# The place of the apply matmuls in TensorE's slot: before or after the transposes of the next unit

**Trace summary.** How to read it: one execution, slowest core, us unless ns; L and a number is a source line. 1 busy time by engine, 2 the same in 40 slices (tenths; PEclk the granted TensorE clock), 3 DMA queues, 4 the chain that set the end, 5 groups by cost and what they waited for, 6 DMA issues and landing times. The chain is left out here.

```text
span 960.6 us, 21481 instructions
## 1 busy us (share of the span) xinstructions
PE 857.1 (89%) x6325; PEld 679.1 (71%) x6326; DVE 645.6 (67%) x2185; ACT 602.9 (63%) x1282; POOL 623.3 (65%) x495
## 2 busy tenths in 40 slices
PE   3679888878569999999999999999999699999996
PEld 2557667667446666666666666666665599999996
DVE  4377989998727777777777777777776445555542
ACT  2046555555127877777777777777777466666662
POOL 1135656666569978888787988878882155555553
PEclk9589989899959999999999999999999699999999
DMA  8510111100065455445546354545440000000000
GB/s 281 184 31 23 46 34 43 33 24 24 1 202 178 156 161 185 141 148 167 174 145 199 121 169 156 174 156 179 154 132 2 0 12 22 22 22 23 23 19 33
DMA packets 92112, 96.03 MB, mean 100 GB/s; under 512 B 7772, under 2 KB 85508, under 8 KB 91940
## 3 DMA queue, kind: packets, MB, share of 16 engines
q1 hardware_dynamic: 90020, 91.30, 29.5%
q10 hardware_dynamic: 1728, 3.15, 1.2%
q0 software_dynamic: 320, 1.05, 0.3%
HBM read 87.32 MB, written 4.23 MB: 95 GB/s over the span
## 5 line engine op out<-in xcount | busy, mean ns | idle before, releaser
L1272 POOL TENSOR_TENSOR b_bias<-b_bias,b_mask_sum 128x1024 f32<-128x1024 f32 x128 | 301.5, 2388 | 71.7 <-DMA b_bias<-in_fside_Bx16xSxS 71.3
L1121 ACT ACTIVATE b_prob<-b_prob,b_lowest 128x256 f32<-128x256 f32 x512 | 223.8, 501 | 4.9 <-DVE b_lowest L1207 4.9
L1207 DVE CUSTOM_DVE_ANT_0 b_prob<-ps,b_bias 128x256 f32<-128x256 f32 x512 | 194.0, 420 | 46.8 <-PE ps L1043 40.0
L1043 PEld LDWEIGHTS ps<-ident,b_prob 128*128 128x128 f32 x1024 | 109.6, 141 | 74.0 <-issue 68.4
L1043 PE MATMUL ps<-ident,b_prob 128*128 128x128 f32 x1024 | 157.2, 284 | 0.9 <-ACT b_prob L1121 0.7
L1128 ACT ACTIVATE b_pT<-ps 128x512 f32<-128x512 f32 x160 | 95.7, 598 | 72.7 <-PE ps L1043 72.7
L1027 PE MATMUL ps<-b_k_side,b_q 32*128 32x512 f32 x768 | 125.7, 432 | 0.5 <-DVE b_lowest L1207 0.5
L1027 PEld LDWEIGHTS ps<-b_k_side,b_q 32*128 32x128 f32 x768 | 63.3, 187 | 27.0 <-issue 8.9
L1215 DVE COPY b_pT<-ps 128x512 f32<-128x512 f32 x96 | 65.9, 686 | 21.8 <-PE ps L1043 21.8
L379 PE MATMUL ps<-c_h_part,w_ff 128*128 128x256 f32 x256 | 74.5, 291 | 0.8 <-DVE c_h_part L1437 0.8
L381 PE MATMUL ps<-c_h_part,w_ff 128*128 128x256 f32 x256 | 73.7, 288 | 0.0
(11 more groups left out here) (202 smaller groups left out, 2096.7 us busy)
## 6 DMA issues: line engine op xcount, KB each, us to landing
b_bias<-in_fside_Bx16xSxS SPq DMA_DIRECT2D x64, 1024.0 KB, 5.3
x_lane<-in_x SPq DMA_DIRECT2D x16, 256.0 KB, 2.8
out<-c_rot SPq DMA_DIRECT2D x16, 256.0 KB, 2.1
b_x_rows<-x SPq DMA_DIRECT2D x15, 256.0 KB, 2.4
a_ada<-ada_scratch ACTq DMA_DIRECT2D x12, 256.0 KB, 3.2
b_ff_raw<-in_ff SPq DMA_DIRECT2D x8, 256.0 KB, 5.0
rows<-in_rows SPq DMA_DIRECT2D x1, 1152.0 KB, 12.2
p_w<-in_L_cond_W SPq DMA_DIRECT2D x1, 1024.0 KB, 9.1
```

What stands on the lines that cost most here:

```text
L1043: last = pe.transpose(ps[:, T_BANK + x % 2, j * P:(j + 1) * P], prob[:, x % NP_, j * P:(j + 1) * P], t["ident"][:, :])
L1121: act.activation(prob[:, r, j * S:(j + 1) * S], prob[:, r, j * S:(j + 1) * S], ACT.Exp, bias=lowest[:, r, j:j + 1], scale=-1.0).then_inc(e ...
L1207: dve.tensor_tensor_reduce(prob[:, r, j * S:(j + 1) * S], ps[:, S_BANK + x % 4, j * S:(j + 1) * S], bias[:, g, 2 * p + j, c, :], -1.0, 3.0 ...
L1272: pool.tensor_tensor(bias[:, g, :, c, :], bias[:, g, :, c, :], mask_sum[l][:, c:c + 1, :].to_broadcast([P, GH, S]), ALU.add).then_inc(bias ...
```

**Timings so far.**

- median of three runs: 964.63 us (962.57 to 964.64)
- profiled execution: 962.41 us
- its span, mean granted TensorE clock: 960.6 us, 0.948
- TensorE busy: 857.1 us (89%)
- VectorE busy: 645.6 us (67%)
- ScalarE busy: 602.9 us (63%)
- GpSimd busy: 623.3 us (65%)
- transposes of probabilities (L1043): 1024, 157.2 us, 284 ns each
- scores (L1027): 768, 125.7 us
- apply (L1057): 1024, 68.5 us

**Reference program.**

```python
x = _ln(src) * (1.0 + scale) + shift
q, k, v = (x @ Wq + bq), (x @ Wk + bk), (x @ Wv + bv)      # split into 16 heads
scores = jnp.einsum('bhqd,bhkd->bhqk', q / math.sqrt(HEAD_DIM), k) + attention_bias
scores = jnp.where(src_mask, -jnp.inf, scores)
probs = jax.nn.softmax(scores, axis=-1)
ctx = jnp.einsum('bhqk,bhkd->bhqd', probs, v)
x = x + (ctx @ Wo + bo)
ff = _gelu2((_ln(x) * g2 + beta2) @ W1 + b1) @ W2 + b2
return x + ff
```

**Patch.** In every slot whose number is a multiple of four, TensorE issues the apply of the finished quad ahead of the transposes of unit k+2; before, it came behind them. The scores of such a slot still come first. The instructions, their waits and the other engines' lists are the same.

```diff
                 if k % 2 == 0 and k + SCORES in here:
                     scores(i, k + SCORES)
+                if k % GU == 0 and k - 1 in here:
+                    apply(i, k - 1)
                 if k + TURNS in here:
                     turn(i, k + TURNS)
-                if k % GU == 0 and k - 1 in here:
-                    apply(i, k - 1)
```

**Estimate beforehand.** TensorE was taken to set the pace in the attention stage. From 964.6 us, 29 us lost in slots 0 and 8 less about 6 given back in slots 4 and 12 made 988; it predicted 987 us, range 974 to 997.

**Effect.** The edit cost 3.0% of the run time.

| | before | after |
|---|---|---|
| median | 964.63 us (962.57 to 965.42, 4 runs) | 993.63 us (989.71 to 996.38, 4 runs) |
| profiled execution | 962.41 us | 996.38 us |
| its span | 960.6 us | 994.6 us |

The ratio of the times is 1.0301, with a 95% interval of 1.0262 to 1.0340: the kernel became 29 us slower.

The account below looks back on a forecast made before the run.

Parts of the forecast that it names:

- The loss in slots 0 and 8: Where ScalarE copies unit k+2, its chain to the context copy shifts 1.0 us (slot 8) or 0.8 us (slot 0): 29 us lost.
- The gain in slots 4 and 12: Where VectorE copies unit k+2, earlier context copy and a saved gap give back 16 x 0.2 to 32 x 0.3, about 6 us.
- The sum: Whole kernel: 964.6 us plus 29 lost less 6 given back, 988 us; the stated prediction was 987 us.
- granted clock of 1.00: Attention stage, 600 to 700 us: TensorE busy 97.99 of 100 us at granted clock 1.00.
- The way to the other side: ScalarE's slack absorbs the delay; 0.3 us saved in all 64 quads, about 946 us; faster by over 0.3% given 0.08.

**Why the prediction was right, and where it was short.**

**The main cause.** TensorE waits for ScalarE's context copy, which in half the quads stands behind a copy that the change made late. A batch has 16 slots, one for each unit (two heads and one block of 128 queries), and the change acts in four of them: 0, 4, 8 and 12. The transposes of the probabilities, of unit k+2 in slot k, that now follow the apply there are copied out by ScalarE in slots 0 and 8 and by VectorE in slots 4 and 12. With the apply ahead in slots 0 and 8, ScalarE gets those transposes 1.0 us later, and its list holds their copy, two exponentials and then the context copy that TensorE's turn back (the transposes of the context) needs. TensorE's wait ahead of the turn back grew from 8.6 to 41.3 us in 32 quads. Three runs show the cause. With the apply ahead in slots 0 and 8 alone the kernel took 991.7 us against 965.0. With the whole change and ScalarE's context copy moved to the front of its slot it took 949.4 us against 963.6. With the whole change and the late copy given to VectorE in all quads (ScalarE took over an earlier one) it took 948.4 us.

**The loss in slots 0 and 8.** The prediction put it at 0.8 and 1.0 us per batch, by shifting ScalarE's chain by the length of the apply and taking off the 0.25 us for which ScalarE was busy anyway in slot 0. The stretches from scores to turn back grew by 0.79 and 0.99 us. This term was right.

**The gain in slots 4 and 12.** It was put at 0.2 to 0.3 us a quad, part of it eaten in slot 4 by VectorE's later copy. The stretch from scores to turn back shortened by 0.33 us in both: one change between kinds of matmul is gone (0.17 us), and the turn back follows the transposes directly, where it stood 0.15 us behind them. So slot 4 itself kept its gain. Part of it was lost in slot 8, ahead of the output projection, as 0.20 us more of waiting for the low part b_c, which VectorE makes from ScalarE's high part. VectorE's timeline, first after, from that later copy in slot 4 to b_c, then before, b_c alone:

```profile
670.48 0.69 DVE L1215 COPY b_pT<-ps 128x512 f32<-128x512 f32 x1 [0.74 <-PE ps L1043]
...
672.91 0.68 DVE L1165 TENSOR_TENSOR b_c<-ps,b_c 128x512 fp32r<-128x512 f32 x1
```

```profile
649.08 0.69 DVE L1165 TENSOR_TENSOR b_c<-ps,b_c 128x512 fp32r<-128x512 f32 x1 [0.55 <-ACT b_c L1095]
```

Before, VectorE stood idle for 0.55 us ahead of b_c; after, it worked from the later copy to b_c without a pause. But the high part was ready only at 672.80, 0.1 us ahead of b_c's start, so VectorE's later copy alone explains no more than about half of the 0.20 us. With the apply ahead in slots 4 and 12 alone the kernel took 957.2 us against 963.6, so this half gave 6.4 us where about 6 were forecast. The sign and the size were right, the engine in part, the place was not.

**The sum.** The prediction's terms make 23 us (29 lost less 6 given back), for 987 us. A batch took 30.46 us in place of 28.96, and 16 times 1.50 us are 24 us, so the terms were right as a sum too. Measured were 29 us, 993.6 us, inside the range of 974 to 997 but near its upper end. The prediction left one thing out: it read the granted clock of 1.00 off the kernel before and had no term for a fall. In the profiled execution after the change the clock fell to 0.50 in four spells where the kernel before has 1.00 from 291 us up to its last apply, which cost about 6.5 us: 1.58 and 1.55 us in two of the thirteen batches, which took 32.0 us, and some 3.45 us in the last one, by the 58.03 us from its turn of x to the last apply against 54.58 us in the kernel with the early apply in slots 0 and 8 alone. A further 3.1 us of that execution's 34.0 came before the attention stage (the stage began at 269.9 against 266.8 us), where no code differs; in the other five profiles it began between 266.9 and 268.5 us. So what this pair of profiles has beyond the 24 us is about 10 us, and these two account for it. The medians have 5 us beyond the 24, and what makes these up is open, since only one execution of the changed kernel has a trace and it was the slowest of the four. The count by batches is itself good to 2 or 3 us only: for the kernel with the early apply in slots 0 and 8 alone it gives 29 us, and 26.8 us were measured.

**The way to the other side** (the delayed chain finds slack and only the saved gap stays, 946 us) did not come about as the kernel stood: ScalarE could not run the context copy ahead, because its list had it last. With ScalarE's context copy first in its slot, or with the late copy given to VectorE, the kernel took 949 and 948 us. That this is near 946 us is in part luck: with the context copy first the quads came down by 0.33 to 0.79 us and not by 0.3 us each, and waits ahead of the projections took part of it back.

**What to carry to other kernels.**

Moving an instruction forward on the busiest engine moves something else back, and the list of the engine that consumes the latter decides the outcome. Look for what stands behind the delayed input in that list, above all a short copy that returns to the busiest engine. Producer order and consumer order belong together: in this kernel, with the apply last, ScalarE's context copy belongs behind the transposes' copy, with the apply first it belongs ahead of it, and either mismatch costs time (993.6 and 978.2 us, against 964 and 949 us when they match).

When a change acts in several slots of a cycle, take them apart by who consumes what. Here half of the slots gained 6 us and the other half lost 27 us.

**What the runs showed of the hardware that was not expected.**

TensorE's granted clock fell to half in the middle of the attention stage, in places where the engine had work. Stretches of the kernel after (busy time of each engine, with the granted clock as PEclk):

```profile
core 0: us, PE busy (x) PEld busy (x) DVE busy (x) ACT busy (x) POOL busy (x), PEclk, DMA share, GB/s
320.00:730.00 410.00, 372.03 (x3207) 267.75 (x3209) 283.80 (x1150) 299.64 (x698) 320.95 (x177) 0.99 0.49 153
400.00:410.00 10.00, 8.68 (x65) 6.71 (x64) 4.71 (x20) 6.03 (x15) 7.17 (x4) 0.83 0.46 144
755.00:765.00 10.00, 10.00 (x63) 7.01 (x62) 5.96 (x26) 5.90 (x15) 0.00 (x0) 0.66 0.01 2
```

The spells began near 404, 588, 755 and 772 us and lasted some 3 to 7 us each; within the first, weight loads of the value projection took 0.33 us where they take 0.19 us at full clock (0.50 and 1.00 of the granted clock are 1.2 and 2.4 GHz). Each spell began 1.3 to 2.1 us after the end of a wait of 1.3 us for the context copy, but 27 of the 31 waits of that length were not followed by one. The Trainium skill's page "TensorE: Matmul & The Clock Gate", section "What's actually happening", states that the clock follows how busy the engine has been recently; the place of the four spells fits that, and nothing here goes further. The kernel with the early apply in slots 0 and 8 alone has the same 32 waits of up to 1.3 us and not one such spell in its profile. The kernel that took 978.2 us (the old order on TensorE, ScalarE's context copy first) has one, near 757 us, and it has no wait of 1.3 us ahead of the turn back. The kernels of 948 to 964 us have none between the start of the stage and the last apply; all seven run at 0.50 for parts of its first 30 us. So these waits do not force a fall, and what decides it is left open. Whether such spells spread the runs of the changed kernel over 989.7 to 996.4 us isn't shown either.

A second thing is what a change between kinds of matmul costs. Between TensorE's weight loads stand 0.36 us from the scores to what follows them, 0.41 us from an apply to transposes, 0.17 us from transposes to an apply, and nothing between two sets of transposes (medians over thirteen batches). The old order of a quad (scores, transposes, apply, transposes) has three such changes and the new one (scores, apply, transposes, transposes) two, which saves 0.17 us. With the 0.15 us ahead of the turn back, a quad that waits for nothing takes 2.73 us in place of 3.06.
